# Attention and feed-forward block on eight cores: packed weight layout, later projection weights, earlier first feed-forward weights, and a shifted output loop

## The edit

The attention weights come in packed by the host so that each partition's part is one run in DRAM, and WQ's tile is laid out by pieces. The small later weights (wku, wvu and tables) are loaded behind the sixth slab instead of the fourth, the other three pieces of WQ behind the eighth instead of the sixth; the planner's hold follows. The first six w1 chunks and WO are loaded in head 14's turn of SyncE's program instead of head 15's. In the last loop, `heads_out` and `second` begin two iterations later; the load loops of SyncE are as before.

```diff
--- before.py
+++ after.py
@@ -88,7 +88,7 @@
             offer("dma", 0.0 if t < 5 else scale.get(t - 5), 1, "x", t)
         if loaded < len(weights):
             name = weights[loaded]
-            hold = {"kvd": 0.0, "wqr": 0.0, "rest": read.get(("kr", 3, 0))}.get(name, 0.0)
+            hold = {"kvd": 0.0, "wqr": 0.0, "rest": read.get(("kr", 5, 0))}.get(name, 0.0)
             if name[0] == "wq":
                 hold = scale.get(18)
             offer("dma", hold, 0 if len(x) > turn else 2, "w", name)
@@ -447,8 +447,8 @@
         return nc.dram_tensor(name, shape, F32, kind="ExternalInput").ap()
 
     xbd, xtd = din("xb", [T, E]), din("xt", [E, 2048])
-    wqd, wqrd, wkrd = din("wq", [E, E]), din("wqr", [E, 512]), din("wkr", [E, 64])
-    wkvdd, wkud, wvud = din("wkvd", [E, 256]), din("wku", [256, E]), din("wvu", [256, E])
+    wqd, wqrd, wkrd = din("wq", [512, 2048]), din("wqr", [128, 4096]), din("wkr", [128, 512])
+    wkvdd, wkud, wvud = din("wkvd", [128, 2048]), din("wku", [128, 2048]), din("wvu", [128, 2048])
     wod, w1d, w2d = din("wo", [E, E]), din("w1", [FF, E]), din("w2", [FF, E])
     b1d, b2d, lobod = din("b1", [128, 32]), din("b2", [128, 8]), din("lobo_bc", [128, H])
     cqd, sqd, cskd = din("cq", [128, 2048]), din("sq", [128, 2048]), din("csk", [64, T])
@@ -523,7 +523,7 @@
             CSK = sb(p, "csk_sb", [64, 3, 512], F32)
             RT = sb(p, "ropetmp", [128, 4, 512], F32)
 
-            WQ = sb(p, "wq_sb", [128, 8, 1024], BF16)
+            WQ = sb(p, "wq_sb", [128, 4, 8, 256], BF16)
         with ExitStack() as a:
             KA = sb(a, "ka", [128, 4, T], BF16)
             VA = sb(a, "va", [128, 2, 32, 130], BF16)
@@ -681,7 +681,7 @@
                 load_keys(h // 2 + 1, 1)
             if h + 1 < H:
                 load_max(h + 1, 0)
-            if h == H - 1:
+            if h == H - 2:
                 e.wait_ge(s_wf, 288)
                 e.wait_ge(s_kev, len(COPIED))
                 for fc in range(6):
@@ -714,7 +714,7 @@
 
     def pool_program(e):
         def load_w(dst, src, n, landed):
-            e.dma_start(out=dst[:, 0:n, :], in_=src.rearrange("(k p) c -> p k c", p=128)
+            e.dma_start(out=dst[:, 0:n, :].rearrange("p k c -> p (k c)"), in_=src
                         ).then_inc(landed, 16)
 
         def load_csk(s):
@@ -737,9 +737,8 @@
             load_csk(s)
         e.memset(KR[96:128, :], 1.0).then_inc(s_vr, 1)
         def load_wq(i):
-            e.dma_start(out=WQ[:, :, 256 * i:256 * i + 256],
-                        in_=wqd[:, 256 * i:256 * i + 256].rearrange("(k p) c -> p k c", p=128)
-                        ).then_inc(s_wqt[i], 16)
+            e.dma_start(out=WQ[:, i, :, :].rearrange("p k c -> p (k c)"),
+                        in_=wqd[128 * i:128 * i + 128, :]).then_inc(s_wqt[i], 16)
 
         load_csk(3)
         load_csk(4)
@@ -754,11 +753,11 @@
                 load_csk(PSTEPS[i][1] + 3)
             elif what == "read" and PSTEPS[i][0] == "qa" and PSTEPS[i][1:] in ((0, 1), (1, 1)):
                 load_cs(PSTEPS[i][1] + 2)
-            if what == "read" and PSTEPS[i] == ("kr", 5, 0):
-                e.wait_ge(s_pd, read_by_dve("kr", 5, 0))
+            if what == "read" and PSTEPS[i] == ("kr", 7, 0):
+                e.wait_ge(s_pd, read_by_dve("kr", 7, 0))
                 for piece in range(1, 4):
                     load_wq(piece)
-            if what == "read" and PSTEPS[i] == ("kr", 3, 0):
+            if what == "read" and PSTEPS[i] == ("kr", 5, 0):
                 load_w(wku, wkud, 2, s_wkt)
                 load_w(wvu, wvud, 2, s_wkt)
                 e.wait_ge(s_vr, 1)
@@ -891,7 +890,7 @@
             else:
                 for dc in range(8):
                     if kind == "q":
-                        wt = WQ[:, dc, part * 128:(part + 1) * 128]
+                        wt = WQ[:, part // 2, dc, (part % 2) * 128:(part % 2) * 128 + 128]
                     else:
                         c = (part if kind == "qa" else 2 + part) * 128
                         wt = WQR[:, dc, c:c + 128]
@@ -995,7 +994,8 @@
                 _, pair, b = STREAM[n]
                 e.wait_ge(s_wqt[pair // 2], 16)
                 for dc in range(8):
-                    ins = e.matmul(bank, WQ[:, dc, pair * 128:(pair + 1) * 128],
+                    c = (pair % 2) * 128
+                    ins = e.matmul(bank, WQ[:, pair // 2, dc, c:c + 128],
                                    XNQ[:, dc, b * 512:(b + 1) * 512],
                                    start=(dc == 0), stop=(dc == 7))
                 ins.then_inc(s_kv, 1)
@@ -1075,13 +1075,13 @@
                                start=(g == 0 and k == 0), stop=(g == 3 and k == 7))
             ins.then_inc(s_oa, 1)
 
-        for n in range(4, 164):
+        for n in range(4, 166):
             if n < 128:
                 hidden(n // 32, n % 32)
-            if 4 <= n < 36:
-                heads_out(n - 4)
-            elif n >= 36:
-                second((n - 36) // 32, (n - 36) % 32)
+            if 6 <= n < 38:
+                heads_out(n - 6)
+            elif n >= 38:
+                second((n - 38) // 32, (n - 38) % 32)
 
 
     def act_program(e):
@@ -1438,6 +1438,12 @@
     def f32(a):
         return np.ascontiguousarray(np.asarray(a, dtype=np.float32))
 
+    def packed(a, pieces=1):
+
+        a = np.asarray(a, dtype=np.float32)
+        k, c = a.shape[0] // 128, a.shape[1] // pieces
+        return f32(a.reshape(k, 128, pieces, c).transpose(2, 1, 0, 3).reshape(pieces * 128, k * c))
+
     x = f32(L0_attn_x)
     c = np.arange(512)
     wqr = np.asarray(L0_attn_Wqr, np.float32).reshape(E, H, 2, 16)
@@ -1445,10 +1451,11 @@
     w1 = np.asarray(L0_ffn_w1, np.float32).reshape(8, 128, 32, 128)
     w2 = np.asarray(L0_ffn_w2, np.float32).reshape(4, 8, 128, 8, 128)
     base = {
-        "wq": f32(L0_attn_Wq),
-        "wqr": f32(wqr.transpose(0, 2, 1, 3).reshape(E, 512)),
-        "wkr": f32(np.concatenate([wkr, wkr[:, 16:32], wkr[:, 0:16]], axis=1)),
-        "wkvd": f32(L0_attn_Wkvd), "wku": f32(L0_attn_Wku), "wvu": f32(L0_attn_Wvu),
+        "wq": packed(L0_attn_Wq, 4),
+        "wqr": packed(wqr.transpose(0, 2, 1, 3).reshape(E, 512)),
+        "wkr": packed(np.concatenate([wkr, wkr[:, 16:32], wkr[:, 0:16]], axis=1)),
+        "wkvd": packed(L0_attn_Wkvd), "wku": packed(L0_attn_Wku),
+        "wvu": packed(L0_attn_Wvu),
         "wo": f32(L0_attn_Wo),
         "w1": f32(w1.transpose(2, 1, 0, 3).reshape(FF, E)),
         "w2": f32(w2.transpose(3, 0, 2, 1, 4).reshape(FF, E)),
```

## The program it belongs to

```python
xn = _layernorm(x, axis=-1)
x = x + attention(xn, Wq, Wqr, Wkr, Wkvd, Wku, Wvu, Wo, lobo_log) + ffn(xn, w1, b1, w2, b2)

# attention
q_c = shape_heads(x @ Wq, DH)
q_r = _rope(shape_heads(x @ Wqr, DR))
latent = x @ Wkvd
k_c = shape_heads(latent @ Wku, DH)
v = shape_heads(latent @ Wvu, DH)
k_r = _rope(x @ Wkr)                       # one for all heads
scores = jnp.einsum('bhqd,bhkd->bhqk', q, k) * scale      # causal
attn = exp_scores / (denom + jnp.exp(lobo_log))
return (attn @ v, heads joined) @ Wo

# ffn
h = float2fix(x @ w1 + b1)
h = float2fix(pwlin_gelu_basic(h))          # piecewise-linear GELU, 33 breakpoints
return float2fix(h @ w2 + b2)
```

## Where the time went without the edit

| | |
|---|---|
| time, median of 2 runs | 1516.17 us (1512.88 to 1519.47) |
| profiled execution, its own time | 1515.53 us |
| its span, slowest core (core 3) | 1514.0 us |
| spans of the eight cores | 1497.3 to 1514.0 us |
| granted TensorE clock, mean of a core | 0.979 to 0.986 of full speed |
| PE, DVE, ACT, POOL busy | 93%, 81%, 70%, 10% of the span |
| chain that ended last | PE 79%, DVE 8%, DMA 5%, issue 4% |

### Profiler output for the unedited kernel

How to read it: one execution, slowest core, us unless ns; L and a number is a source line. 1 busy time by engine, 2 the same in 40 slices (tenths; PEclk the granted TensorE clock), 3 DMA queues, 4 the chain that set the end, 5 groups by cost and what they waited for, 6 DMA issues and landing times.

```text
span 1514.0 us, 36330 instructions; the slowest of 8 cores (1497.3 to 1514.0 us)
## 1 busy us (share of the span) xinstructions
PE 1410.3 (93%) x11296; PEld 781.9 (52%) x11296; DVE 1229.2 (81%) x1555; ACT 1062.9 (70%) x1716; POOL 151.4 (10%) x316
## 2 busy tenths in 40 slices
PE   4379899999999999999999999889989999999997
PEld 3365354665656656566565665444434444444443
DVE  6868577899999999899999999149888988888851
ACT  3342344888888888888888888687768787878710
POOL 2030000000110001100000000003220000000011
PEclk9699999999999999999999999999999999999998
DMA  8594102214433153330201101337766556656574
GB/s 208 162 218 79 27 2 51 52 34 97 80 68 77 35 107 71 68 78 6 54 13 27 40 2 17 113 87 232 231 208 195 185 185 198 195 181 193 184 214 144
DMA packets 86022, 167.32 MB, mean 111 GB/s; under 512 B 28192, under 2 KB 34496, under 8 KB 85248
## 3 DMA queue, kind: packets, MB, share of 16 engines
q1 hardware_dynamic: 65344, 104.03, 23.4%
q0 software_dynamic: 20496, 60.96, 17.9%
HBM read 154.30 MB, written 35.65 MB: 125 GB/s over the span
## 4 chain that ended last, share of the span: by engine, by line
PE 79%; DVE 8%; DMA 5%; issue 4%; ACT 1%; DVEq 0%; POOL 0%; SPq 0%; ACTq 0%; POOLq 0%
PE ps L1012 16%; PE ps L927 16%; PE ps L1074 13%; PE ps L1030 13%; PE ps L974 9%; PE ps L998 3%; PE ps L1059 2%; DMA xts<-xt 2%; PE ps L945 2%; PE ps L954 2%; DMA csk_sb<-csk 2%; DVE mx L1308 1%; DMA w1c<-w1bf 1%; DVE bnst L1236 1%; PE ps L1015 1%
## 5 line engine op out<-in xcount | busy, mean ns | idle before, releaser
L1308 DVE TENSOR_REDUCE mx<-ps 128x1 f32<-128x1024 f32 (+3 forms) x640 | 641.3, 1057 | 59.4 <-PE ps L932 34.3
L1142 ACT ACTIVATE et<-ps 128x512 bf16<-128x512 f32 x1088 | 581.5, 601 | 131.7 <-PE ps L974 76.7
L1012 PE MATMUL ps<-qh,ka 115*128 115x512 bf16 (+3 forms) x1280 | 386.5, 347 | 4.8 <-ACT et L1142 2.3
L927 PE MATMUL ps<-ka,qh 112*128 112x512 bf16 (+1 forms) x1152 | 330.3, 366 | 2.4 <-DVE mx L1308 1.4
L974 PEld LDWEIGHTS ps<-va,et 128*128 128x128 bf16 x4352 | 214.8, 97 | 96.3 <-issue 22.3
L1030 PE MATMUL ps<-xnTq,w1c 128*128 128x512 bf16 x1024 | 246.3, 384 | 8.1 <-DMA w1c<-w1bf 7.7
L974 PE MATMUL ps<-va,et 128*128 128x65 bf16 x4352 | 246.7, 193 | 7.0 <-DVE ytok L1345 5.4
L1012 PEld LDWEIGHTS ps<-qh,ka 115*128 115x128 bf16 x1280 | 118.7, 97 | 96.9 <-issue 25.1
L1030 PEld LDWEIGHTS ps<-xnTq,w1c 128*128 128x128 bf16 x1024 | 100.8, 99 | 131.3 <-issue 14.1
L1178 ACT ACTIVATE t<-ps,b1t 128x512 f32<-128x512 f32 x128 | 86.8, 681 | 99.5 <-PE ps L1030 99.4
L1204 ACT ACTIVATE g<-t,biases 128x1024 f32<-128x1024 f32 x128 | 145.4, 1137 | 0.2
(11 more groups left out here) (108 smaller groups left out, 1324.0 us busy)
## 6 DMA issues: line engine op xcount, KB each, us to landing
w1c<-w1bf SPq DMA_DIRECT2D x128, 256.0 KB, 3.5
w2c<-w2bf SPq DMA_DIRECT2D x128, 256.0 KB, 3.2
xtile<-xb SPq DMA_DIRECT2D x32, 512.0 KB, 6.5
w1bf<-w POOLq DMA_DIRECT2D x8, 1024.0 KB, 10.0
w2bf<-w POOLq DMA_DIRECT2D x8, 1024.0 KB, 10.6
xts<-xt POOLq DMA_DIRECT2D x32, 256.0 KB, 5.1
rsd<-os POOLq DMA_DIRECT2D x32, 256.0 KB, 3.6
rl<-rsd POOLq DMA_DIRECT2D x32, 256.0 KB, 4.4
```

The source lines that it names most:

```text
L927: ins = e.matmul(bank[:, m:m + wd], QH[0:112, hd % 3, oi * 128:(oi + 1) * 128], KA[0:112, hd % 4, at + m:at + m + wd], start=True, stop=no ...
L1012: ins = e.matmul(bank[:, at:at + w], KA[0:115, h % 4, kt * 128:(kt + 1) * 128], QH[0:115, h % 3, q0:q0 + w], start=True, stop=not own)
L1142: e.activation(weights(U)[:, 0:w], bank[:, 0:w], AF.Exp, scale=SCALE96).then_inc(s_ex, 1)
L1308: e.reduce_max(MX[:, oi, at:at + 1], slot(n)[:, 0:w], axis=AX.X).then_inc(s_mx, 1)
```

## Forecast, written ahead of the run

TensorE, alternating first- and second-layer groups at about 3.46 us a pair, was taken as the bound. 89 iterations growing by 3.3 + 1.8 = 5.1 us add 450 us: 1516 + 450 - 17 = 1949 us, range 1810 to 2040.

## Timing with the edit

The edit cost 34.4% of the run time.

The changed kernel takes 2048.5 us (median of 11 runs, 2025.1 to 2169.2) where the kernel before takes 1516.4 (median of 10). In some executions of either kernel the cores of one die show a lower clock and the time is some per cent longer; the ratios in this document leave these executions out, the medians hold them. The ratio is 1.344, with a 95% interval of 1.339 to 1.349; 1.344 times 1516.4 is 2038 us. The profiled execution took 2029.0 us, and its slowest core (core 0) spans 2027.5 us. So the kernel is a third slower, at the upper edge of the forecast range.

The account below looks back on a forecast made before the run.

Parts of the forecast that it names:

- The main cause: Last loop: w1 loads lose their two-iteration lead, so each of the 89 first-layer groups 39 to 127 waits.
- The clock: Last loop: eight matmuls after each wait run at half clock, 1.8 us more an iteration; without it 295 us, not 450.
- The wait: Last loop, before each of 89 first-layer groups: 0.4 us issue, 2.6 to 2.9 landing, 0.15 start, some 3.3 us.
- The gains: Rotated key wait, w1 wait and last transposed heads wait shrink or vanish: together some 17 us off the time.
- which wait the later weights would shorten: TensorE's 17.8 us wait for a rotated key slab, table behind bulk weights: packing and later weights give back about 9.
- the wait for the last transposed heads: TensorE's 3.0 us wait before the last loop's second-layer groups: filled by two more first-layer groups.
- a wait of 4.9 us for the first w1 chunk: TensorE's w1 wait at the end of attention: falls away with the sooner load, 4.9 us.

## Looking back

### Why the prediction was right in its mechanism and 80 us short

**The main cause, as forecast.** The last loop's `second` groups were moved two iterations later, but SyncE still issued each w1 chunk in program order behind a w2 chunk that waits for a second-layer group to free its buffer. The forecast was that 89 first-layer groups would each wait for a load issued only as the second-layer group just before them ended. So it was: 89 waits, 334.1 us together. With the loop's start put back the kernel took 1505.1 us; with the shifted loop kept and only the w1 loads issued two places sooner it took 1502.7 us; the changed kernel takes 2048.5. That isolates the order of the loads against the loop.

**The clock, as forecast in kind.** The forecast had the group behind each wait run at half clock. In the loop the granted clock is 0.73 to 0.76 where it was 0.99, so that TensorE runs part of its time at the lower of its two levels, 1.2 instead of 2.4 GHz; each of the 89 groups behind a wait took 2.3 us or more where eight matmuls otherwise take 1.9. That it comes from TensorE's idling is shown by a run in which the wait was filled with 16 spare matmuls: their weight is 322 us of busy time, and the kernel still got 193 us faster than with the waits left empty, with all matmuls at full speed again. The Trainium skill describes this in "TensorE: Matmul & The Clock Gate", section "HAM oscillation — how this bites in real kernels": a loop whose short bursts of matmuls each wait for a DMA falls back to the cold clock again and again. The traces here agree: 0.73 to 0.76 with the gaps, 0.99 over the whole kernel with the gaps filled.

**Sizes that were off.** The prediction was 1949 us, 433 us more than before; the spans of the slowest cores (1514.0 and 2027.5 us) differ by 513.5 us. Three terms:

- The wait was put at 3.3 us: 0.4 to the issue, 2.6 to 2.9 for the landing and 0.15 to start. It was 3.75 us on average (0.49, 3.13 and 0.14): 331 us more of waits where 294 were summed. The median landing was right (2.9 us), but a chain of 89 waits pays the mean of the landings, and some took up to 6.5 us. The kernel before had shown slow landings too: its one long wait in this loop, 2.8 us, was for a load that took 9.1 us.
- The clock was put at 1.8 us an iteration, from a single gap, with the first-layer group alone slow, and cost 2.2 us: 194 us instead of 160. It was made up otherwise. The first-layer matmuls took 114 us longer, less than the forecast had, and the second-layer ones 71 us, which the sum had at nothing: their groups of eight too took up to 3.2 us instead of 1.9. That 1.8 us came near is in part luck.
- The gains were put at 17 us; up to the loop the slowest core is 11.6 us ahead. With the w1 loads issued two places sooner the whole kernel took 13.7 us less than before (1502.7 against 1516.4).

These are 37, 34 and 5 us, and with 4 us lost in rounding the sum they make the 80 us. The timed median lies a little higher still (532 us over before). By its ratio to the kernel before, 1.344, the changed kernel takes 2038 us; that this still lies within the range of 1810 to 2040 us, with 2 us to spare, is luck as well.

**A step that missed: which wait the later weights would shorten.** The prediction took TensorE's one wait of 17.8 us for a rotated key slab to be the one behind the bulk weights, and expected half of it back. That wait is 17.5 us after, and 17.8 us with the old loop put back; the table loads weren't its cause. It ends at 72 us after, while the later weights went out at 91 us before and at 99 us after. In the trace of before, VectorE works through this wait on the statistics and the scaling of x tiles, with no pause over 0.2 us, and comes to the rotated key at 70.7 us: TensorE waited for VectorE's work and not for a load. What the change did take away was VectorE's own wait of 8.8 us for a table slab, which TensorE had seen as a wait of 8.2 us for a normalised tile at about 114 us; between 72 and 125 us its longest wait for such a tile is now 2.0 us (4.6 with the old loop put back). VectorE's waits for x tiles grew instead (4.4 us before, 6.0 after, 9.3 with the old loop put back). The first stage ends 3 to 6 us sooner on the slowest cores, and some 2 us sooner on the mean of the eight.

**A second one: the wait for the last transposed heads.** This wait, 3.0 us before, was to be filled by the two more first-layer groups, and a wait of 4.9 us for the first w1 chunk was to fall away. Both are gone, but the next first-layer group then came to wait 4.3 us for the seventh w1 chunk, which SyncE's program issues only behind the transposes. The output projection, for its part, no longer waited for VectorE to empty its banks (3.2 us before), which the prediction hadn't in its sum.

### What to carry to other kernels

Where one queue serves two rings of buffers in program order, a load waits for whatever the load ahead of it waits for: before shifting the consumer of one ring, count how many groups lie between the one that releases the queue and the one that needs the load, and hold that time against the slow landings, not the median. Here two groups of lead cost nothing, one cost 50 us and none cost 525 us; moving the loads two places in the queue's program made the shift free. The Trainium skill has the rule in "DMA: Bandwidth & Descriptors", section "Rules for kernel authors", issue the DMA early and wait for it late; the runs agree (1502.7 against 2048.5 us), and show that an unchanged issue loop can become late because the other side moved.

### What the runs showed of the hardware

The lower clock reached past the group that had waited: in the changed kernel the second-layer groups, which had no idle time before them, took 439 to 483 ns a matmul instead of 379, and bear 71 of the 185 us by which the two layers' matmuls got slower. The length of the wait alone didn't decide whether the lower clock followed: in the changed kernel it followed all 89 waits, of 3.3 us and more, and in the kernel before the one wait of 2.8 us; with w1 one place sooner it followed a wait of 2.1 us and not one of 2.7 us. Spare matmuls in the waits made the kernel 193 us faster although they delivered nothing.
